# Attention B's transposes and value products moved in their blocks, and two edits in the feed-forward

## The chip, the cores and the metric

The kernel runs on one core of a Trainium2 chip. The metric is the device time of one execution in microseconds (us). Three runs of the kernel before took 2405.22 us in the median (2400.92 to 2405.32).

The engines each work through their own instructions in order and wait for each other by semaphores: TensorE (PE; its weight loads are listed apart as PEld), VectorE (DVE), ScalarE (ACT), GpSimd (POOL) and SyncE (SP), which here only issues DMAs.

## The reference

The input is x with 8 sequences of 512 tokens of 256 numbers, float32, so 4096 tokens or 32 tiles of 128. Four layers are applied one after another, each as x = x + layer(layernorm(x)): attention A, a feed-forward, attention B, and the same feed-forward with the same weights.

```python
# attention B: 16 heads of 16 numbers, over one sequence of 512
scores = einsum('bihd,bjhd->bhij', q, k) / sqrt(16) + bias[h, i - j]
out = einsum('bhij,bjhd->bihd', softmax(scores, axis=-1), v) @ W_out + b_out
# feed-forward: one shared expert, two of eight routed experts per token
shared = (silu(x @ Ws1) * (x @ Ws3)) @ Ws2
h = silu(einsum('td,edf->tef', x, We1)) * einsum('td,edf->tef', x, We3)
out = (shared + einsum('tef,efd,te->td', h, We2, w)) / 3
```

Attention A has the same size and is not touched by the change.

## The kernel before

The four layers are built one after another (`build_attention_a`, `build_ffn`, `build_attention_b`, `build_ffn`), each with its own tiles and semaphores and a barrier behind it.

**Attention B** works on one tile of 128 query tokens at a time, 32 in all. A tile has 16 blocks, one per head. All engines run the same loop, `step(i, k)` over tile i, with eight tiles written out in the loop's body (`run`, L841), and inside it blocks s = 0 to 15. What an engine does in a block is fixed by numbers in a table (L858 to L864): `PE_QK = 1` says that TensorE does the projection of q and k in block 1, and so on. The order within a block is that of the code. There is no other planner: an engine is as far as its queue and its waits let it be.

In block s of tile i:

- TensorE computes the scores of head s (`scores`, L1307), 128 queries by 512 keys, into one of three banks. It waits for VectorE to have read the head three before.
- VectorE (`add_bias`, L1153) adds the position bias, writes the sum to `e_t` (a ring of eight heads) and takes the row's extremum.
- ScalarE (`exp`, L1063) turns it into exponentials in place.
- TensorE transposes the exponentials of an older head, four blocks of 128 by 128 (`transpose_e`, L1315), the head `LAG` = 5 blocks back, as the last thing in its block. Even heads go to bank ET[0], odd ones to ET[1]; a transpose waits until the head two before it was copied from the same bank.
- ScalarE copies even heads from ET[0] to `e_T`, in odd blocks, ahead of its exponential (`copy_et`, L1072); VectorE copies odd heads from ET[1], in odd blocks, behind its bias addition (`copy_et`, L1163). In block s VectorE copies head s - 6.
- Four heads form a group. When all four are copied, TensorE multiplies them with the values (`values`, L1327, 16 x 4 small matmuls in 32 columns each). `PE_PV` = 11 puts group 0 in block 11, group 1 in block 15, groups 2 and 3 in blocks 3 and 7 of the next tile. ScalarE copies the result (`copy_o`, L1079), group 0 in block 12.

Beside this TensorE prepares the tile four ahead and finishes the tiles two and three behind, in the blocks of the table: q/k projection in block 1 (`project_qk`, L1256), the transposes of the normalised attention result in 3 (`transpose_out`, L1340), of the next x in 5 (`transpose_x`, L1246), the output product in 6 (`output`, L1347), transposes of the value products in 8 (`transpose_o`, L1334), the value projection in 10 (`project_v`, L1268) and the four sets of transposes of q and k in blocks 10, 12, 13 and 15 (`transpose_parts`, L1292, n = 0 to 3). They share two banks, M[0] and M[1]:

- `transpose_x` writes M[0] and waits until VectorE has added the bias to the q/k projection there (`add_qk`, L1131, in VectorE's block 3).
- set n = 2 waits for ScalarE's copy of set 0 (`copy_t`, L1058, in ScalarE's block 9, behind that block's exponential); set n = 3 waits for VectorE's copy of set 1 (`copy_t`, L1145, in VectorE's block 13, behind the copy of an odd head).
- the first scores of every fourth tile wait for ScalarE's copy of set 3 (block 14), since a new sequence's keys begin there.

VectorE's other work has blocks too: the statistics of a coming x in 1 (`statistics`), the residual in 7, the division in 8, the bias of v in 10.

**The feed-forward** first runs the shared expert over 16 pairs of tiles in four slices each, 64 steps q. TensorE does in step q the two up products (L2302) and the down product of step q - 2 (`shared_down`, L2316). The down results of a tile lie in one of three banks. VectorE adds the finished tile to the residual (`add_residual`, L2015), in front of its product of step q (`shared_hid`), where q % 4 = 2; the first down product of a pair waits for the residual of the tile three before. SP stores each residual and loads the next. Between, VectorE, POOL and TensorE work out the routing.

Then the routed experts go over 71 tiles of rows gathered by expert. POOL gathers rows four tiles ahead (L1828) and adds each finished tile to the output by a scatter (L1840); a scatter waits for the one before it. The weights of four experts lie in a ring of four slots. When an expert is done, SP loads the expert four later into its slot (`replace_expert`, `load_expert`): one DMA of 2 MB for the up weights, one of 1 MB for the down weights, and signals it when both have landed (`signal_expert`).

Of the kernel before, what the change touches and what calls it, by code (L numbers as in the profile page):

```python
# [4 lines left out]
F32 = mybir.dt.float32  # L5
# [5 lines left out]
P = 128  # L11
D = 256
KD = D // P
# [729 lines left out]
def build_attention_b(nc, x_in, W_qkv, b_qkv_d, W_out, b_out, x_out, ext_d):  # L743

    N = TILES
    with ExitStack() as ctx:
# [111 lines left out]
        LAG = 5  # L858
        PE_QK, PE_OUT, PE_XT, PE_WO, PE_OT, PE_V = 1, 3, 5, 6, 8, 10
        PE_T = {10: 0, 12: 1, 13: 2, 15: 3}  # L860
        PE_PV, ACT_O = 11, 12
# [185 lines left out]
        def _(act):  # L1047
# [47 lines left out]
            def step(i, k):  # L1095
                for s in range(16):
                    if (s - LAG) % 2 == 0 and has(16 * i + s, LAG):
                        copy_et(i, s - LAG)
                    g = group_of(s, ACT_O)
                    if g is not None and has(4 * i + g, 0):  # L1100
                        copy_o(i, g, k)
                    exp(i, s)
                    if s == ACT_OUT and has(i, 3):
                        copy_o_T(i - 3)
                    if s == ACT_XT:
                        copy_xn_T(i + AHEAD + 1, k + AHEAD + 1)
                    if s in ACT_T:
                        copy_t(i + AHEAD, k + AHEAD, ACT_T[s])
# [10 lines left out]
        def _(dve):  # L1119
# [86 lines left out]
            def step(i, k):  # L1206
                for s in range(16):
# [3 lines left out]
                    if (s - LAG) % 2 == 0 and has(16 * i + s, LAG + 1):  # L1211
                        copy_et(i, s - LAG - 1)
# [22 lines left out]
        def _(pe):  # L1235
# [130 lines left out]
            def step(i, k):  # L1366
                m = i + AHEAD
                for s in range(16):
# [20 lines left out]
                    if has(16 * i + s, LAG):  # L1389
                        transpose_e(i, s - LAG)  # L1390

            run(pe, step)
            for s in range(-LAG, 0):
                transpose_e(N, s)
            for group in (4 * N - 2, 4 * N - 1):
                values(group, group)
# [20 lines left out]
FF = 512  # L1417
# [35 lines left out]
def build_ffn(nc, tag, x_in, Wg, Ws1, Ws3, Ws2, up_d, down_d, x_out, rows_d):  # L1453
# [4 lines left out]
    with ExitStack() as ctx:  # L1458
# [133 lines left out]
        w_loaded = [sem(f"w_loaded{i}") for i in range(SLOTS)]  # L1592
        experts_ready = sem("experts_ready")
# [45 lines left out]

        def load_expert(eng, e):  # L1640
# [9 lines left out]
        def _(sp):  # L1650
# [26 lines left out]
            def signal_expert(e):  # L1677
                sp.wait_ge(w_loaded[e % SLOTS], 2 * 16 * (e // SLOTS + 1))
                sp.nop(nofuse=True).then_inc(experts_ready, 1)

            def replace_expert(e):

                end = sp.value_load(ends_int[0:1, e - SLOTS:e - SLOTS + 1], min_val=0, max_val=SLOT_TILES)
                wait_apart(sp, y_ps, end + STEPS)
                load_expert(sp, e)
# [274 lines left out]
        def _(dve):  # L1960
# [175 lines left out]
            for q in range(STEPS):  # L2136
                if q >= KF + LAG and q % KF == LAG:
                    u = (q - LAG) // KF - 1
                    add_residual(GT * u)
                    add_residual(GT * u + 1)  # L2140
                shared_hid(q)
# [370 lines left out]
```

## Time and profile before

| | before |
|---|---|
| median of 3 runs | 2405.22 us |
| the profiled execution | 2402.14 us |
| its span, first to last instruction | 2400.4 us |
| mean granted TensorE clock | 0.973 |
| PE busy | 2235.5 us (93%) |
| PEld busy | 1761.8 us (73%) |
| DVE busy | 1655.8 us (69%) |
| ACT busy | 1356.4 us (57%) |
| POOL busy | 1227.2 us (51%) |

The profiled execution is one run among others; its time is the span and what lies around it. Busy time counts an engine's instructions and not its waits. A busy PE is not a PE at its peak: its matmuls are pipelined, and their ends are modelled, so that neighbours overlap in the listing. What a change is worth is read from the stage that it is in. Attention B's scores run from about 1103 to 1812 us of the span; the second feed-forward follows up to the end.

### The profile page before, as it was taken

To read this page: it belongs to the slowest core of one execution; us is meant where nothing else is said; L and a number is where in the kernel's file an instruction comes from. 1 tells how busy PE (TensorE), PEld (TensorE's weight loads), DVE (VectorE), ACT (ScalarE), POOL (GpSimd) and SP (SyncE) were. 2 spreads that over 40 slices of the span, in tenths; PEclk is the share of its full clock that TensorE was granted. 3 is DMA by queue.
4 is the path that set the end of the run, shared out by engine and by line. 5 is a ranking of instruction groups with operands and counts; after the bars stand their busy time and mean duration, and the time that the engine had idled before them with its cause. 6 is when DMAs were issued, how large, how long until landed. Compare 5 with 4: busy or idle time off the path is not lost. (4 is left out here: it accounts for less than half of the span.)

```text
span 2400.4 us, 63509 instructions
## 1 busy us (share of the span) xinstructions
PE 2235.5 (93%) x17580; PEld 1761.8 (73%) x17581; DVE 1655.8 (69%) x4290; ACT 1356.4 (57%) x3083; POOL 1227.2 (51%) x1539
## 2 busy tenths in 40 slices
PE   7999999879999999957999999998997999999997
PEld 4555555369988888835777777777775999888886
DVE  7999999766754444536888887887885676544443
ACT  5999999754233223315777777777774533222222
POOL 5788888551635556654333433433333243555564
PEclk9999999989999999988999999999998999999999
DMA  4777777653545443333111111111113354444432
GB/s 126 186 194 193 186 193 192 155 175 114 174 112 134 121 103 55 55 101 115 45 44 47 38 44 42 44 44 38 48 44 95 116 170 168 105 102 108 100 55 42
DMA packets 229027, 253.38 MB, mean 106 GB/s; under 512 B 24322, under 2 KB 195074, under 8 KB 224706
## 3 DMA queue, kind: packets, MB, share of 16 engines
q1 hardware_dynamic: 196770, 194.58, 28.2%
q0 software_dynamic: 27264, 37.46, 9.6%
q10 hardware_dynamic: 4800, 18.88, 2.1%
q8 instruction: 108, 1.77, 0.3%
q14 instruction: 85, 0.70, 0.1%
HBM read 134.62 MB, written 82.41 MB: 90 GB/s over the span
## 5 line engine op out<-in xcount | busy, mean ns | idle before, releaser
L2392 PE MATMUL f_bank<-f_ring,f_late_r 128*128 x1704 | 459.1, 405 | 3.5 <-issue 3.5
L1153 DVE CUSTOM_DVE_ANT_0 ab_e_t<-ab_s,ab_toep 128x512 f32<-128x512 f32 x512 | 346.9, 688 | 130.7 <-PE ab_s L1307 129.9
L1063 ACT ACTIVATE ab_e_t<-ab_e_t,ab_neg_max 128x512 f32<-128x512 f32 x512 | 363.3, 721 | 23.1 <-DVE ab_neg_max L1153 22.5
L435 ACT ACTIVATE aa_e_t<-aa_s,aa_neg_max 128x512 f32<-128x512 f32 x512 | 349.8, 708 | 32.7 <-DVE aa_neg_max L512 32.1
L512 DVE TENSOR_REDUCE aa_neg_max<-aa_s 128x1 f32<-128x512 f32 x512 | 333.2, 677 | 20.6 <-PE aa_s L640 18.6
L2392 PEld LDWEIGHTS f_bank<-f_ring,f_late_r 128*128 128x128 f32 x1704 | 301.3, 189 | 60.1 <-issue 6.5
L1315 PE MATMUL ab_et<-ab_ident_r,ab_e_t 128*128 128x128 f32 x2048 | 319.2, 279 | 21.6 <-DVE ab_e_T L1163 19.1
L989 POOL TENSOR_SCALAR ab_parts<-ab_qk 128x512 fp32r<-128x512 f32 x68 | 100.6, 1497 | 446.1 <-DVE ab_qk L1131 446.0
L1315 PEld LDWEIGHTS ab_et<-ab_ident_r,ab_e_t 128*128 128x128 f32 x2048 | 231.3, 141 | 91.7 <-ACT ab_e_t L1063 41.8
L1928 ACT ACTIVATE f_gate<-f_bank 128x512 f32<-128x512 f32 x142 | 84.9, 598 | 356.8 <-PE f_bank L2392 356.8
L2213 DVE TENSOR_TENSOR f_hid_T_low<-f_bank,f_hid_T_high 128x512 fp32r<-128x512 f32 x142 | 98.2, 691 | 261.6 <-ACT f_hid_T_high L1939 261.6
L1307 PE MATMUL ab_s<-ab_k_T,ab_q_apart 128*128 128x512 f32 x512 | 248.2, 486 | 16.0 <-DMA ab_q_apart<-ab_q_T 8.2
L640 PE MATMUL aa_s<-aa_qk_T,aa_k_T 128*128 128x512 f32 x512 | 246.9, 517 | 3.9 <-ACT aa_e_t L435 3.2
L1072 ACT ACTIVATE ab_e_T<-ab_et 128x512 f32<-128x512 f32 x256 | 153.2, 598 | 139.0 <-PE ab_et L1315 139.0
L2302 PE MATMUL f_bank<-f_ring,f_shared_w 128*128 128x256 f32 x1536 | 211.0, 287 | 6.5 <-DVE f_hid L2001 3.3
L2302 PEld LDWEIGHTS f_bank<-f_ring,f_shared_w 128*128 128x128 f32 x1536 | 195.5, 193 | 7.7 <-DVE f_hid L2001 3.8
L1828 POOL DMA_INDIRECT f_late<-token_rows,f_idx_get x142 | 144.0, 1014 | 97.4 <-POOL f_idx_get L1826 97.4
L640 PEld LDWEIGHTS aa_s<-aa_qk_T,aa_k_T 128*128 128x128 f32 x512 | 91.5, 189 | 137.1 <-issue 74.0
L1163 DVE COPY ab_e_T<-ab_et 128x512 f32<-128x512 f32 x256 | 175.6, 686 | 2.5 <-PE ab_et L1315 2.5
L2414 PE MATMUL f_bank<-f_ring,f_hid_T_high 128*128 x1136 | 170.1, 292 | 1.5 <-ACT f_hid_T_high L1939 1.5
L1840 POOL DMA_INDIRECT out_x<-f_late,f_idx_add x71 | 113.9, 1605 | 101.1 <-DMA out_x<-f_late,f_idx_add 54.8
L1840 POOL DMA_INDIRECT after_f<-f_late,f_idx_add x71 | 113.2, 1594 | 102.4 <-DMA after_f<-f_late,f_idx_add 60.6
(249 smaller groups left out, 4687.8 us busy)
## 6 DMA issues: line engine op xcount, KB each, us to landing
f_ring<-experts_up SPq DMA_DIRECT2D x10, 2048.0 KB, 8.2
ab_q_apart<-ab_q_T SPq DMA_DIRECT2D x66, 256.0 KB, 3.9
aa_k_T<-aa_qk_T SPq DMA_DIRECT2D x128, 128.0 KB, 2.5
experts_up<-aa_w_split SPq DMA_DIRECT2D x32, 512.0 KB, 3.4
f_ring<-experts_up ACTq DMA_DIRECT2D x6, 2048.0 KB, 8.7
f_ring<-experts_down SPq DMA_DIRECT2D x10, 1024.0 KB, 11.0
token_rows<-f_xn_all SPq DMA_DIRECT2D x16, 518.0 KB, 9.2
aa_w_raw<-in_L_ffn_We SPq DMA_DIRECT2D x32, 256.0 KB, 2.7
```

Of the source, the lines that this page charges most:

```text
L435: nc.scalar.activation(e_t[:, g, e, :], S[e][:], ACT.Exp, bias=shift, scale=-1.0, accum_out=den[:, g, e:e + 1]).then_inc(exp_done, 1)
L512: nc.vector.tensor_reduce(neg_max[:, 4 * (g % 2) + e:4 * (g % 2) + e + 1], S[e][:], AX.X, ALU.min)\
L640: nc.tensor.matmul(S[e][:], k_T[:, p, e, g * P:(g + 1) * P], qk_T[:, p, e, :, :].rearrange("p c r -> p (c r)"), start=True, stop=True).the ...
L1063: nc.scalar.activation(e_t[:, q, :], e_t[:, q, :], ACT.Exp, bias=neg_max[:, q:q + 1], scale=-1.0)\
L1153: nc.vector.tensor_tensor_reduce(out=e_t[:, s % 8, :], in0=S[(k * 16 + s) % 3][:], in1=toep[:, s, at:at + SEQ], scale=1.0, scalar=3.0e38, ...
L1163: nc.vector.tensor_copy(e_T[:, g % 2, s % 4, :, :], psum_heads(ET[1][:])).then_inc(et_by_dve, 1)
L1307: nc.tensor.matmul(S[(k * 16 + s) % 3][:], q_apart[:, k % 2, s, :], k_T[:, k // IB % 2, s // 2, :], start=True, stop=True).then_inc(s_done, 1)
L1315: last = nc.tensor.transpose(ET[s % 2][:, c * P:(c + 1) * P], e_t[:, s % 8, c * P:(c + 1) * P], ident[:])
L1840: pool.indirect_dma_start(out=x_out[:, :], in_=y_t[:, r, :], in_offset=None, compute_op=ALU.add, out_offset=bass.IndirectOffsetOnAxis(ap=i ...
L2302: last = nc.tensor.matmul(bank[:, 0:PAIR], shared_w[:, up_block(k, w_part, col + f * P)], xn_T(x_part, k, u), start=w_part + x_part + k == ...
L2392: last = nc.tensor.matmul(bank[:], x_T_parts[x_part][:, p, k, :], ring[:, slot, up_weights(k, w_part, col)], start=x_part + w_part + k == ...
L2414: last = nc.tensor.matmul(Y[p][:, 0:D], hid_T_parts[h_part][:, p, k * P:(k + 1) * P], ring[:, slot, down_weights(k, w_part)], start=h_part ...
```

## The change

In attention B the one lag becomes three: TensorE transposes the head six blocks back instead of five; ScalarE's and VectorE's copies stay in their blocks (`ACT_LAG` = 5; VectorE copied head s - 6 before and does so now). The value products move two blocks later, `PE_PV` 11 to 13: group 0 in block 13, groups 1 to 3 in blocks 1, 5 and 9 of the next tile. ScalarE's copy of their result stays in blocks 12, 0, 4 and 8. What is left after the loop is written out anew: ten blocks with three value products and six transposes.

In the feed-forward VectorE adds the residual one step earlier, behind the product of that step (q % 4 = 1) and no longer ahead of the next. The replaced experts' weights come in eight DMAs (four of 512 KB for the up weights, four of 256 KB for the down weights), of which two are under way at a time: each waits until the one two before it has landed.

```diff
@@ -855,10 +855,10 @@
 
 
 
-        LAG = 5
+        PE_LAG, ACT_LAG, DVE_LAG = 6, 5, 6
         PE_QK, PE_OUT, PE_XT, PE_WO, PE_OT, PE_V = 1, 3, 5, 6, 8, 10
         PE_T = {10: 0, 12: 1, 13: 2, 15: 3}
-        PE_PV, ACT_O = 11, 12
+        PE_PV, ACT_O = 13, 12
         ACT_OUT, ACT_XT = 2, 3
         ACT_T = {9: 0, 12: 2, 14: 3}
         DVE_STATS, DVE_QK, DVE_Y, DVE_O, DVE_V, DVE_T1 = 1, 3, 7, 8, 10, 13
@@ -1094,8 +1094,8 @@
 
             def step(i, k):
                 for s in range(16):
-                    if (s - LAG) % 2 == 0 and has(16 * i + s, LAG):
-                        copy_et(i, s - LAG)
+                    if (s - ACT_LAG) % 2 == 0 and has(16 * i + s, ACT_LAG):
+                        copy_et(i, s - ACT_LAG)
                     g = group_of(s, ACT_O)
                     if g is not None and has(4 * i + g, 0):
                         copy_o(i, g, k)
@@ -1208,8 +1208,8 @@
                     if isinstance(i, int) and i == 0 and s % 4 == 0:
                         dve.wait_ge(toep_loaded[s // 4], 2 * 16)
                     add_bias(i, k, s)
-                    if (s - LAG) % 2 == 0 and has(16 * i + s, LAG + 1):
-                        copy_et(i, s - LAG - 1)
+                    if (s - DVE_LAG) % 2 == 1 and has(16 * i + s, DVE_LAG):
+                        copy_et(i, s - DVE_LAG)
                     if s == DVE_O and has(i, 2):
                         divide(i - 2, k)
                     if s == DVE_T1:
@@ -1386,14 +1386,16 @@
                     g = group_of(s, PE_PV)
                     if g is not None and has(4 * i + g, 0):
                         values(4 * i + g, 4 * (k + BODY) + g)
-                    if has(16 * i + s, LAG):
-                        transpose_e(i, s - LAG)
+                    if has(16 * i + s, PE_LAG):
+                        transpose_e(i, s - PE_LAG)
 
             run(pe, step)
-            for s in range(-LAG, 0):
-                transpose_e(N, s)
-            for group in (4 * N - 2, 4 * N - 1):
-                values(group, group)
+            for s in range(PE_PV - 3):
+                g = group_of(s, PE_PV)
+                if g is not None:
+                    values(4 * N + g, 4 * N + g)
+                if s < PE_LAG:
+                    transpose_e(N, s - PE_LAG)
 
             wait(pe, t_by_act, 3 * (N + AHEAD))
             for j in (N - 2, N - 1):
@@ -1590,6 +1592,7 @@
         ids_ready = sem("ids_ready")
         routed = sem("routed")
         w_loaded = [sem(f"w_loaded{i}") for i in range(SLOTS)]
+        piece_loaded = [sem(f"piece_loaded{i}") for i in range(2)]
         experts_ready = sem("experts_ready")
         idx_get_ready = sem("idx_get_ready")
         x_loaded = [sem(f"x_loaded{r}") for r in range(4)]
@@ -1637,6 +1640,8 @@
 
             return s_raw(f)[:, 0:2 * D].rearrange("p (k g n) -> p k g n", k=KD, g=2)
 
+        PIECES = 2 * KD + KF
+
         def load_expert(eng, e):
             slot = ring[:, e % SLOTS, :].bitcast(F32)
             eng.dma_start(slot[:, 0:KD * 4 * FF].rearrange("p (k l n) -> p k l n", k=KD, l=2),
@@ -1675,14 +1680,32 @@
                                  xn_all[:, t:t + 4, :]).then_inc(rows_stored, 16)
 
             def signal_expert(e):
-                sp.wait_ge(w_loaded[e % SLOTS], 2 * 16 * (e // SLOTS + 1))
+                if e < SLOTS:
+                    sp.wait_ge(w_loaded[e % SLOTS], 2 * 16)
+                else:
+                    for a in range(2):
+                        sp.wait_ge(piece_loaded[a], 16 * (PIECES // 2 * (e - SLOTS + 1)))
                 sp.nop(nofuse=True).then_inc(experts_ready, 1)
 
             def replace_expert(e):
 
                 end = sp.value_load(ends_int[0:1, e - SLOTS:e - SLOTS + 1], min_val=0, max_val=SLOT_TILES)
                 wait_apart(sp, y_ps, end + STEPS)
-                load_expert(sp, e)
+                slot = ring[:, e % SLOTS, :].bitcast(F32)
+                for n in range(PIECES):
+                    if n > 1:
+                        sp.wait_ge(piece_loaded[n % 2], 16 * (PIECES // 2 * (e - SLOTS) + n // 2))
+                    part, half = n // 2, n % 2
+                    if part < KD:
+                        at = (2 * part + half) * 2 * FF
+                        rows = up_d[e * D + part * P:e * D + (part + 1) * P, half, :]
+                        sp.dma_start(slot[:, at:at + 2 * FF], rows).then_inc(piece_loaded[n % 2], 16)
+                    else:
+                        k = n - 2 * KD
+                        at = KD * 4 * FF + k * 2 * D
+                        rows = down_d[e * FF + k * P:e * FF + (k + 1) * P, :, :]
+                        sp.dma_start(slot[:, at:at + 2 * D], rows.rearrange("p l n -> p (l n)"))\
+                            .then_inc(piece_loaded[n % 2], 16)
 
             load_tokens(0)
             load_tokens(1)
@@ -2134,11 +2157,11 @@
             mean_and_var(3)
             low(1)
             for q in range(STEPS):
-                if q >= KF + LAG and q % KF == LAG:
-                    u = (q - LAG) // KF - 1
+                shared_hid(q)
+                if q + 1 >= KF + LAG and (q + 1) % KF == LAG:
+                    u = (q + 1 - LAG) // KF - 1
                     add_residual(GT * u)
                     add_residual(GT * u + 1)
-                shared_hid(q)
                 if q + 1 < KF:
                     shared_low(q + 1)
                 if q + 4 < PAIRS:
```

## Rows read from the trace of the kernel before

**Rows 1.** Busy time by stretch: length, PE, PEld, DVE, ACT, POOL, clock, DMA share, GB/s.

```profile
1300.00:1500.00 200.00, 190.51 (x2184) 153.98 (x2183) 163.14 (x426) 153.65 (x295) 73.71 (x72) 0.99 0.15 41
...
2100.00:2400.00 300.00, 280.79 (x1698) 242.05 (x1697) 139.30 (x393) 82.59 (x168) 171.51 (x225) 0.98 0.40 82
```

**Rows 2.** Timeline of PE, attention B: start, us, instruction, [idle before <- releaser].

```profile
1402.23 0.48 PE L1307 MATMUL ab_s<-ab_k_T,ab_q_apart 128*128 128x512 f32 x1
1403.33 0.63 PE L1315 MATMUL ab_et<-ab_ident_r,ab_e_t 128*128 128x128 f32 x4 [0.62 <-DVE ab_e_T L1163]
1404.04 0.46 PE L1292 MATMUL ab_m<-ab_ident_r,ab_parts 128*128 128x128 f32 x4
1404.43 1.08 PE L1327 MATMUL ab_o<-ab_e_T,ab_v_t 128*32 128x128 f32 x32
1405.44 0.66 PE L1315 MATMUL ab_et<-ab_ident_r,ab_e_t 128*128 128x128 f32 x4
1405.85 0.48 PE L1307 MATMUL ab_s<-ab_k_T,ab_q_apart 128*128 128x512 f32 x1
...
1406.53 0.48 PE L1307 MATMUL ab_s<-ab_k_T,ab_q_apart 128*128 128x512 f32 x1
1406.85 1.88 PE L1256 MATMUL ab_m<-ab_w_qkv,ab_xn_T 128*128 128x512 f32 x4
1408.56 0.60 PE L1315 MATMUL ab_et<-ab_ident_r,ab_e_t 128*128 128x128 f32 x4
...
1412.65 0.38 PE L1246 MATMUL ab_m<-ab_ident_r,ab_xn 128*128 128x128 f32 x2
...
1414.43 0.63 PE L1315 MATMUL ab_et<-ab_ident_r,ab_e_t 128*128 128x128 f32 x4
...
1427.79 0.48 PE L1307 MATMUL ab_s<-ab_k_T,ab_q_apart 128*128 128x512 f32 x1
```

**Rows 3.** Timeline of DVE in the same tile.

```profile
1402.50 0.69 DVE L1163 COPY ab_e_T<-ab_et 128x512 f32<-128x512 f32 x1
1403.10 0.68 DVE L1145 CAST ab_q_T<-ab_m 128x512 fp32r<-128x512 f32 x1
...
1407.89 0.68 DVE L1163 COPY ab_e_T<-ab_et 128x512 f32<-128x512 f32 x1
...
1409.64 0.69 DVE L1153 CUSTOM_DVE_ANT_0 ab_e_t<-ab_s,ab_toep 128x512 f32<-128x512 f32 x1 [0.41 <-PE ab_s L1307]
...
1411.47 0.68 DVE L1131 TENSOR_TENSOR ab_qk<-ab_m,ab_b_qkv 128x512 f32<-128x512 f32 x1
...
1413.60 0.69 DVE L1163 COPY ab_e_T<-ab_et 128x512 f32<-128x512 f32 x1
```

**Rows 4.** Timeline of ACT in the same tile.

```profile
1405.05 0.58 ACT L1058 ACTIVATE ab_k_T<-ab_m 128x512 fp32r<-128x512 f32 x1
1406.13 0.60 ACT L1072 ACTIVATE ab_e_T<-ab_et 128x512 f32<-128x512 f32 x1 [0.50 <-PE ab_et L1315]
```

**Rows 5.** Waits, 1940 to 2022 us: engine, waited for, us, times, longest.

```profile
PEld f_bank L2316 <- issue: 2.4, 6, 0.6
DVE f_x_r L2015 <- DMA f_x_r<-after_b: 2.3, 1, 2.3
PE f_bank L2316 <- DVE f_x_r L2015: 1.4, 6, 0.4
```

**Rows 6.** Busy time by stretch, at three loads of an expert's weights.

```profile
2130.00:2136.00 6.00, 5.11 (x31) 4.05 (x29) 2.60 (x7) 1.47 (x3) 1.79 (x2) 1.00 0.97 349
2177.00:2183.00 6.00, 4.57 (x28) 3.63 (x27) 2.15 (x7) 1.47 (x3) 1.80 (x2) 1.00 0.87 306
2224.00:2230.00 6.00, 4.17 (x21) 3.31 (x20) 2.05 (x5) 1.47 (x3) 1.81 (x2) 0.84 0.84 292
```

**Rows 7.** Timeline of POOL at one of these loads.

```profile
2124.38 1.60 POOL L1840 DMA_INDIRECT out_x<-f_late,f_idx_add  x1 [1.01 <-PE f_bank L2383]
...
2134.21 1.61 POOL L1840 DMA_INDIRECT out_x<-f_late,f_idx_add  x1 [6.06 <-DMA out_x<-f_late,f_idx_add]
```

## The prediction

> **What bounds the kernel now.** I read the busy time by stage first. In attention B (1300 to 1500 us) TensorE is busy 190.51 of 200 us, VectorE 163.14 and ScalarE 153.65 [rows 1]: TensorE sets the pace, and VectorE has 37 us over, about 4 us per tile of 21.94 us (from the first scores of one tile at 1405.85 to those of the next at 1427.79 [rows 2]). In the expert part of a feed-forward (2100 to 2400 us) TensorE is busy 280.79 of 300 us and the DMA engines 40% [rows 1]. Then I read the timelines of TensorE, VectorE and ScalarE beside each other through one tile of attention B [rows 2 to 4], to see for each of TensorE's waits which copy ended it; then the waits of the feed-forward [rows 5], and what happens where an expert's weights are loaded [rows 6, 7].
>
> What one tile shows: an undisturbed block takes 0.68 us (1405.85 to 1406.53), its exponentials' transposes start 0.32 after its scores (as the projection does at 1406.85), and the next scores start 0.41 after the transposes (1405.44 to 1405.85) [rows 2]. In block 14 the transposes come 1.10 us after the scores (1402.23, 1403.33), 0.14 after VectorE's copy of the head two back ended (1402.50 + 0.69) [rows 2, 3]. That is a wait of 1.10 - 0.32 = 0.78 us. In block 6 the transposes (1414.43) again stand 0.14 behind a copy's end (1413.60 + 0.69), behind the output product; I size this wait at 0.2 (bounds 0 and 0.4). So about 0.98 us per tile goes on waits that an older transpose would not have. 0.14 us from a copy's end to TensorE, and 0.69 us from the start of four transposes to the copy that waits for them (1405.44 to 1406.13 [rows 2, 4]), are the two latencies used below.
>
> **Attention B, part by part.** The number of instructions per tile is unchanged; only order and waits move. ScalarE keeps its lag of 5 and VectorE copies head s - 6 in odd blocks, as before. What is new: that head used to be transposed in block s - 1, and is now transposed in block s itself, behind everything else of that block. VectorE's queue is in order, so the copy holds back all that follows it. And the value products move from blocks 3, 7, 11, 15 to 1, 5, 9, 13, all odd, ahead of the very transposes that VectorE waits for.
>
> *Removed:* with transposes one block later the copy two back is older when it is needed; the 0.98 us go, if nothing takes their place.
>
> *Added, block 1 to block 5.* Block 1 on TensorE holds scores, the q/k projection (1406.85 to 1408.56, 1.71 us [rows 2]), now also a value product (1404.43 to 1405.44, 1.01, and about 0.14 more for changing over, an estimate), then the transposes. VectorE copies at 1407.89 today, 1.36 after the scores [rows 2, 3]; it will copy 0.32 + 1.71 + 1.15 + 0.69 = 3.87 after them. Behind that copy stand the statistics, two bias additions, the next copy, and the q/k bias addition, whose end frees the bank into which TensorE transposes the next x in block 5. On VectorE from that copy's start to the end of the q/k addition: 1411.47 + 0.68 - 1407.89 = 4.26, less the 0.41 in which it sat idle before the bias addition at 1409.64 [rows 3], 3.85. From the transposes of block 1 to the transposes of x: 0.69 + 3.85 + 0.14 = 4.68. TensorE reaches these today 4.09 after (1408.56 to 1412.65), and without the value product of block 3 after 4.09 - 1.15 = 2.94 [rows 2]. New wait: 1.74 us (bounds 1.4 and 1.9, by the change-over and the latencies).
>
> *Added, block 13 to block 15.* VectorE's copy in block 13 (1402.50) is followed by its share of the q/k transposes (1403.10, 0.68 [rows 3]); the fourth set of these transposes, in block 15 (1404.04 [rows 2]), waits for it. Now: 0.69 + 0.60 (1402.50 to 1403.10) + 0.68 + 0.14 = 2.11 from the transposes of block 13. TensorE gets there after 0.41 + 0.68 + 0.32 = 1.41. New wait 0.70 (0.5 to 0.9). Today the wait in block 14 covers most of it: what goes there is late here.
>
> *Added, smaller.* ScalarE copies an even head in block 9 before the first set of q/k transposes, and must now wait for block 10, which holds the value projection; the third set, in block 13, waits for that copy. I take 0.2 (0 to 0.4; the nearest row is the 0.14 of slack that a copy's end leaves elsewhere). At every fourth tile, 7 times, the first scores need ScalarE's copy of the fourth set (1405.05, 0.58 [rows 4]). The value product that lay between them is gone from block 15: the copy is done 0.69 + 0.58 + 0.14 = 1.41 after the transposes, the scores come 0.39 + 0.41 = 0.80 after (1404.04 to 1404.43, and the 0.41 above). 0.6 us, more if the exponential ahead of it is late; I take 1.0 (0 to 1.4), 7 us in all. After the loop three value products follow instead of two: 1 us.
>
> Sum: 1.74 + 0.70 + 0.2 - 0.98 = 1.66 per tile; 31 tiles, as the first has no older heads: 51 us. With 7 and 1: **59 us longer**.
>
> **Feed-forward.** *Residual sooner:* TensorE sat idle 1.4 us in 6 places for the residual addition, its weight loads 2.4 us at the same line [rows 5]. Done a step earlier, this goes: about 1.9 per feed-forward. VectorE now waits inside the step for the down product just ahead; that holds back statistics in the early steps, where I charge up to 1 us. One residual row came 2.3 us late by DMA [rows 5]; the stores ahead of it start sooner too, so most of that wait moves with it; I count a gain of 1. Net 2 us each, 4 for both (bounds -1 and 8).
>
> *Split loads:* the second to fourth replaced expert each held a scatter up. It normally starts 1.01 after the address copy; at 2134.21 it started 6.06 after [rows 7], and TensorE was busy only 5.11, 4.57 and 4.17 of 6 us in these stretches while the DMA engines stood at 84 to 97% [rows 6]: 0.89 + 1.43 + 1.83 = 4.15 us idle, about 8 for both feed-forwards, 12 with the half clock after the third. Eight pieces, at most two under way, leave less queued ahead of a scatter, but the same bytes cross more scatters, and POOL runs one scatter after another, so that small delays add up. I take 5 us saved (bounds: 12 saved, 6 lost). SP has nothing else queued there, and the slot is needed three experts later, so the load itself may be slower.
>
> The Trainium skill, "DMA: Bandwidth & Descriptors", section "Queues, rings and completion order", says that each DMA engine takes turns between queues packet by packet; by it the scatter has its turn beside a long load as beside a short one, the split saves nothing, and the sum is 5 us more. The row of 6.06 us does not look like turns taken from the start.
>
> **Sum.** The profiled execution took 2402.14 us (span 2400.4, 1.7 around it), 3.1 under the median of 2405.22. 2402.1 + 59 - 4 - 5 = 2452; against the median **2455 us**.
>
> **Rivals.** (1) *The waits are covered* (0.10): VectorE's 4 us of idle time per tile take up the later copies, and only the 0.98 us show: 2405.2 - 30 - 9 = 2366. For: the idle time is there. Against: it does not lie between block 1 and block 5, where 0.41 us is all [rows 3]. It decides at a bank freed within 2.94 us of block 1's transposes. (2) *The clock falls too* (0.12): in the stretch from 2224 us, with 1.83 us idle, the granted clock was 0.84, so part of it ran at 1.2 GHz; in the one from 2177, with 1.43 idle, it was 1.00 [rows 6]; no row shows what 1.74 in every tile does. 0.16 of 6 us is 1 us, in 31 tiles 31 to 50 more: about 2495. [...] (3) *The split saves nothing* (0.25): for it the unchanged bytes and POOL's serial scatters, against it the 84 to 97%; 2460. (4) *Attention's new and old waits cancel* (0.03): 2405. The forecast itself has 0.50.
>
> **How the numbers follow.** Low ends together: 31 x (1.4 + 0.5 + 0 - 1.2) = 22, no scores wait, less 4 and 12: about 2411. High ends: 31 x (1.9 + 0.9 + 0.4 - 0.8) = 74, with 10, 1, 1 and 6: about 2497. Range 2410 to 2497; it leaves out rival 1 and the upper half of rival 2. 0.2% (5 us) is what a measurement can tell. Faster 0.10 (rival 1), same 0.03, slower 0.87.
>
> **What would show it.** The tile's period near 23.6 us instead of 21.94; no wait in block 14; in block 1 VectorE idle some 2 us before its copy, for TensorE; TensorE waiting for the q/k addition ahead of the transposes of x, 1.7 us; 0.7 for VectorE's share before the fourth set; in the feed-forward no residual wait of TensorE, and scatter delays under 3 us. The prediction is wrong if the q/k addition is done before TensorE asks for its bank.

## The result, and the profile after

The changed kernel takes **2455.4 us** (median; 2455.18 to 2455.88) against 2403.07 for the kernel before on the same chip: a ratio of 1.022, interval 1.0202 to 1.0237. The forecast was 2455, in a range from 2410 to 2497. The span of the profiled execution went from 2400.4 to 2453.4 us: 53.0 longer.

By stage, between the starts of the same instructions in both traces: attention B, from its first scores to the second feed-forward's first shared step, takes 805.1 us instead of 742.2 (62.9 longer; forecast 59). The shared steps take 174.3 and 175.1 us instead of 178.0 and 177.7 (6.3 shorter; forecast 4), the experts 345.0 and 350.3 instead of 349.3 and 349.8 (3.8 shorter; forecast 5). The sum is good, but several of its terms are not. The first difference is firm: in five other traces with the old attention B that stage takes 740.8 to 743.1 us. The differences of a few us in the feed-forward are less so, as its stages vary by as much among traces of the same code (below).

From the pages: busy times of the changed kernel, then one group of instructions before the change and after it (busy and mean ns, then idle time before and what ended it):

```profile
PE 2246.2 (92%) x17580; PEld 1754.8 (72%) x17581; DVE 1646.5 (67%) x4290; ACT 1364.9 (56%) x3083; POOL 1227.0 (50%) x1539
...
L1163 DVE COPY ab_e_T<-ab_et 128x512 f32<-128x512 f32 x256 | 175.6, 686 | 2.5 <-PE ab_et L1315 2.5
...
L1163 DVE COPY ab_e_T<-ab_et 128x512 f32<-128x512 f32 x256 | 176.3, 689 | 144.0 <-PE ab_et L1315 143.4
```

VectorE's copy of the transposed exponentials now has 144.0 us of idle time ahead of it in all, waiting for TensorE, where it had 2.5. VectorE had spare time before as well; it now lies where it holds back VectorE's own queue. The same thing in one tile, on VectorE (timeline: start, us, instruction, idle time before and its releaser), to be read against [rows 3]:

```profile
1401.33 0.69 DVE L1153 CUSTOM_DVE_ANT_0 ab_e_t<-ab_s,ab_toep 128x512 f32<-128x512 f32 x1
...
1404.25 0.69 DVE L1163 COPY ab_e_T<-ab_et 128x512 f32<-128x512 f32 x1 [2.23 <-PE ab_et L1315]
1404.85 0.42 DVE L1123 BATCH_NORM_STATS2 ab_stats<-ab_x_t 128x6 f32<-128x256 f32 x1
1405.40 0.18 DVE L1126 BATCH_NORM_AGGREGATE ab_mean_var<-ab_stats 128x2 f32<-128x6 f32 x1
1405.70 0.69 DVE L1153 CUSTOM_DVE_ANT_0 ab_e_t<-ab_s,ab_toep 128x512 f32<-128x512 f32 x1
...
1407.54 0.68 DVE L1131 TENSOR_TENSOR ab_qk<-ab_m,ab_b_qkv 128x512 f32<-128x512 f32 x1
...
1421.31 0.69 DVE L1163 COPY ab_e_T<-ab_et 128x512 f32<-128x512 f32 x1 [1.02 <-PE ab_et L1315]
1421.92 0.68 DVE L1145 CAST ab_q_T<-ab_m 128x512 fp32r<-128x512 f32 x1
```

The copy of block 1 waits 2.23 us for transposes that TensorE issues behind the projection and the value product. All that follows is in order: statistics, two bias additions, the next copy, and only then the q/k addition (L1131), which ends at 1408.22. In block 13 the same: 1.02 us idle, then the cast (L1145).

TensorE at the other end of these two chains, two tiles later in the same kernel, against [rows 2]:

```profile
1447.89 0.48 PE L1307 MATMUL ab_s<-ab_k_T,ab_q_apart 128*128 128x512 f32 x1
1448.20 1.88 PE L1256 MATMUL ab_m<-ab_w_qkv,ab_xn_T 128*128 128x512 f32 x4
1450.01 1.08 PE L1327 MATMUL ab_o<-ab_e_T,ab_v_t 128*32 128x128 f32 x32
1451.03 0.66 PE L1315 MATMUL ab_et<-ab_ident_r,ab_e_t 128*128 128x128 f32 x4
...
1453.32 0.60 PE L1315 MATMUL ab_et<-ab_ident_r,ab_e_t 128*128 128x128 f32 x4
1453.93 0.50 PE L1307 MATMUL ab_s<-ab_k_T,ab_q_apart 128*128 128x512 f32 x1
1455.84 0.41 PE L1246 MATMUL ab_m<-ab_ident_r,ab_xn 128*128 128x128 f32 x2 [1.40 <-DVE ab_qk L1131]
...
1468.11 0.66 PE L1315 MATMUL ab_et<-ab_ident_r,ab_e_t 128*128 128x128 f32 x4
1468.52 0.48 PE L1307 MATMUL ab_s<-ab_k_T,ab_q_apart 128*128 128x512 f32 x1
1468.84 0.60 PE L1315 MATMUL ab_et<-ab_ident_r,ab_e_t 128*128 128x128 f32 x4
1469.19 0.47 PE L1307 MATMUL ab_s<-ab_k_T,ab_q_apart 128*128 128x512 f32 x1
1470.23 0.51 PE L1292 MATMUL ab_m<-ab_ident_r,ab_parts 128*128 128x128 f32 x4 [0.57 <-DVE ab_q_T L1145]
```

Three things are to be seen. The x transposes wait 1.40 us for the q/k addition. The fourth set of q/k transposes waits for VectorE's cast (0.57 us). And block 14 has no wait any more: the exponentials' transposes stand 0.32 us after the scores (1468.52, 1468.84), where they stood 1.10 us after them before. The first wait is there in every tile (waits: us in total, times, longest):

```profile
PE ab_m L1246 <- DVE ab_qk L1131: 44.3, 32, 1.4
```

One tile of the changed kernel (stretch, then its length, PE busy, PEld, DVE, ACT and POOL busy with instructions, granted clock, DMA share, GB/s):

```profile
1399.90:1423.64 23.74, 21.76 (x246) 17.17 (x246) 18.16 (x49) 17.57 (x34) 8.17 (x8) 1.00 0.15 40
```

The period is 23.74 us (forecast 23.60, before 21.94), and the granted clock stays at 1.00.

### The profile page after: what moved, and what is told of

Read it like the earlier page. It is cut to its first block and busy times, and to the rows that moved or that the text cites. A ratio compares the mean times of both kernels' runs of the same rounds, so it can differ in the third digit from the quotient of the medians.

```text
span 2453.4 us, 63581 instructions
## 1 busy us (share of the span) xinstructions
PE 2246.2 (92%) x17580; PEld 1754.8 (72%) x17581; DVE 1646.5 (67%) x4290; ACT 1364.9 (56%) x3083; POOL 1227.0 (50%) x1539
## 3 DMA queue, kind: packets, MB, share of 16 engines
q8 instruction: 106, 1.74, 0.3%
## 5 line engine op out<-in xcount | busy, mean ns | idle before, releaser
L1153 DVE CUSTOM_DVE_ANT_0 ab_e_t<-ab_s,ab_toep 128x512 f32<-128x512 f32 x512 | 338.4, 684 | 61.9 <-PE ab_s L1307 59.0
L1163 DVE COPY ab_e_T<-ab_et 128x512 f32<-128x512 f32 x256 | 176.3, 689 | 144.0 <-PE ab_et L1315 143.4
```

Of the source, the lines that this page charges most:

```text
L1153: nc.vector.tensor_tensor_reduce(out=e_t[:, s % 8, :], in0=S[(k * 16 + s) % 3][:], in1=toep[:, s, at:at + SEQ], scale=1.0, scalar=3.0e38, ...
```

## The experiments

The theory was: three changes of order lie on top of each other in attention B. An older transpose takes away the wait of block 14; a later copy on VectorE delays the q/k addition, and TensorE waits for it in block 5; the cast of block 13 comes late for block 15. The rivals were that the value products cost the time by themselves, and that the older transposes gain nothing.

**1. The q/k addition ahead of the copy.** The changed kernel, with the addition taken out of the queue behind the copy of block 1.

```diff
-        DVE_STATS, DVE_QK, DVE_Y, ... = 1, 3, 7, ...
+        DVE_STATS, DVE_QK, DVE_Y, ... = 1, 1, 7, ...
+                    if s == DVE_QK:
+                        add_qk(i + AHEAD)
                     if (s - DVE_LAG) % 2 == 1 and has(16 * i + s, DVE_LAG):
                         copy_et(i, s - DVE_LAG)
...
-                    if s == DVE_QK:
-                        add_qk(i + AHEAD)
```

> The changed kernel, with one edit: in block 1 VectorE adds the bias of the q/k projection ahead of its copy of the odd head, no longer in block 3 behind two more bias additions and a copy. Theory (the copy, now of a head transposed in the same block, holds back the addition that frees the bank for the transposes of x): TensorE's wait in block 5, 1.6 us of its 3.66, goes; the 0.26 us in block 4 and the 0.78 in block 15 stay; the tile's period falls from 23.74 to about 22.1 and the time by 31 x 1.6 = 50 us to about 2405. Rival (VectorE as a whole is late with its copies, and it matters little which of its instructions stands first): the wait only moves, period above 23.2, time above 2438.

Measured: 2405.1 us, 1.0007 (0.9996 to 1.0018). The period falls from 23.74 to 22.15. TensorE's timeline of this kernel:

```profile
1403.17 0.51 PE L1292 MATMUL ab_m<-ab_ident_r,ab_parts 128*128 128x128 f32 x4 [0.57 <-DVE ab_q_T L1145]
...
1410.61 0.50 PE L1307 MATMUL ab_s<-ab_k_T,ab_q_apart 128*128 128x512 f32 x1
1410.95 0.38 PE L1246 MATMUL ab_m<-ab_ident_r,ab_xn 128*128 128x128 f32 x2
```

The x transposes follow the scores by 0.34 us and wait for nothing. The wait for the cast is unchanged, 0.57, as this edit doesn't touch it. One moved addition gives back 50 us, 1.59 us per tile: by itself the wait in block 5 is nearly as large as the net loss of 1.80 per tile.

**2. The older transposes without the moved value products.** The changed kernel, with the value products where they were (and the code after the loop written to match).

```diff
-        PE_PV, ACT_O = 13, 12
+        PE_PV, ACT_O = 11, 12
```

> The changed kernel with the value products back in blocks 11, 15, 3 and 7; the transposes stay six blocks back. Theory (the lag alone sets VectorE's copy into the block of its transposes, and the value product in block 1 only makes that later): the wait in block 5 shrinks by the 1.15 us of a value product that again stands between, to about 0.6; the 0.7 us in block 15 stays, as the copy in block 13 still waits; no wait at every fourth tile; period 22.3, time about 2408. Rival (the move of the value products is the whole cost, an older transpose by itself only gains): no wait in blocks 5, 14 and 15, period 20.95, time about 2365.

Measured: 2419.6 us, 1.007 (1.005 to 1.009). The period is 22.59. Of the 1.80 us that a tile lost, 0.65 came with the transposes and 1.15 with the value products. TensorE's timeline of this kernel:

```profile
1403.98 0.51 PE L1292 MATMUL ab_m<-ab_ident_r,ab_parts 128*128 128x128 f32 x4 [0.56 <-DVE ab_q_T L1145]
...
1413.44 0.41 PE L1246 MATMUL ab_m<-ab_ident_r,ab_xn 128*128 128x128 f32 x2 [0.65 <-DVE ab_qk L1131]
```

Both waits are there without the moved products. My expectation missed by 12 us: the wait of block 5 was 0.84 (by the blocks' lengths, each from one head's scores to the next) where I had 0.6, and every fourth tile lost 0.5 where I had none. The rival, that older transposes by themselves gain, is out: they lose here, with VectorE's queue in its old order.

**3. All three VectorE items ahead of what delays them.** Experiment 1, with the statistics in block 2 and the cast in block 12.

```diff
-        DVE_STATS, ..., DVE_T1 = 1, ..., 13
+        DVE_STATS, ..., DVE_T1 = 2, ..., 12
```

> The changed kernel with three edits to VectorE's order: the q/k addition ahead of the copy in block 1, the statistics in block 2 instead of 1, its copy of the second set of q/k transposes in block 12 instead of 13. Theory (these three stand behind a copy that waits for its own block's transposes, and nothing else is late): the waits in blocks 4, 5 and 15 go, 0.26 + 1.6 + 0.78 = 2.65 us per tile; period 21.1, with some 1.1 us more at every fourth tile; time 2455 - 82 = 2373, below the kernel before. Rival (VectorE has too little time left, so that the waits come back in other blocks): period near 21.9, time about 2400.

Measured: 2375.4 us, 0.9877 (0.9858 to 0.9896). The period is 21.08, that is 0.86 less than before the change: what the older transposes are worth once these waits don't take their place (forecast 0.98). VectorE's new order without the older transposes was not run; the kernel before has no such wait in blocks 4, 5 and 15 that it could remove (0.68, 0.90 and 2.12 us, 1.15 of the last being a value product). TensorE's timeline of this kernel, blocks 14 and 15:

```profile
1413.90 0.48 PE L1307 MATMUL ab_s<-ab_k_T,ab_q_apart 128*128 128x512 f32 x1
1414.58 0.48 PE L1307 MATMUL ab_s<-ab_k_T,ab_q_apart 128*128 128x512 f32 x1
1414.90 0.46 PE L1292 MATMUL ab_m<-ab_ident_r,ab_parts 128*128 128x128 f32 x4
```

The fourth set follows the scores by 0.32 us: no wait. One is left: every fourth tile still loses 1.75 us in block 15, where the next tile's first scores wait for ScalarE's copy.

**4. The cast alone.** The changed kernel, with only the cast in block 12 (DVE_T1 from 13 to 12).

> The changed kernel with one edit: VectorE's copy of the second set of q/k transposes stands in its block 12, where no copy waits ahead of it, no longer in block 13. Theory (the wait in block 15 is a second, separate one): block 15 falls from 1.77 to 1.0 us, the wait in block 5 stays, 31 x 0.78 = 24 us less, of which the longer wait at every fourth tile (1.75 in place of 1.10 us) takes 4 back: about 2435. Rival (the tile is paced by VectorE, and what goes in block 15 comes back in block 5): 2455.

Measured: 2425.0 us, 1.0124 (1.0102 to 1.0146); the kernel before took 2396.8 in this set, so the ratio is what compares, and it is near the expected 1.013. The period is 22.97, 0.77 less than after the change; block 5 keeps its full length of 3.66. So the two waits add: 1.59 (experiment 1) and 0.77 here are 2.36 of the 2.66 between 23.74 and 21.08, and the rest fits the statistics: block 4 falls from 0.93 to 0.67 in experiment 3. They were not moved alone.

**5 to 7. The feed-forward by its parts.** The kernel before with both feed-forward edits, with the residual alone, and with the split loads alone.

> Attention B of the kernel before, the two edits in the feed-forward kept. Theory: attention B cost 63 us by the two traces and the feed-forwards gained 8 to 10, so about 2394. Rival (the two feed-forwards differ by chance between the profiles): 2403.

> The kernel before with one edit: the residual is added one step earlier; whole-expert loads and attention B as before. Theory (the 0.43 us that the down product waited for the residual go in some five steps of each feed-forward, and part is lost where a residual row comes late behind the stores of the gathered rows): by the two traces the 64 shared steps became 3.6 and 2.5 us shorter, so 2403 - 6 = 2397. Rival (the shortening comes from the loads, or is chance): 2403.

> The kernel before with one edit: the replaced experts' weights come in eight DMAs with two under way. Theory (several scatters are each held up by about 1 us in place of one by 3.4 to 5, and POOL passes every delay on): by the two traces the expert parts became 4.3 us shorter and 0.5 us longer, so 2403 - 4 = 2399. Rival (two under way are short enough a queue, the waits at the loads go): 2403 - 16 = 2387.

Measured: 2393.9 us, 0.9963 (0.9949 to 0.9977); 2399.1, 0.9982 (0.997 to 0.9993); 2398.6, 0.9979 (0.9969 to 0.9989). Each edit gains about 4 us, and together they give 9.6; within the intervals that is their sum.

**8. Smaller loads, one at a time.** Experiment 5, with the eight pieces of 512 and 256 KB, two under way, made 24 of 128 KB, one under way.

```diff
-        PIECES = 2 * KD + KF
+        PIECES = 8 * KD + 2 * KF
...
-                    if n > 1:
-                        sp.wait_ge(piece_loaded[n % 2], ...)
+                    if n > 0:
+                        sp.wait_ge(piece_loaded[0], 16 * (PIECES * (e - SLOTS) + n))
```

> Attention B of the kernel before, the changed feed-forward, with a replaced expert's weights in 24 DMAs of 128 KB, one at a time. Theory (what a scatter waits for is what is queued ahead of it, and the weights have some 100 us to come): each scatter is held up by less than 0.5 us, the waits at the loads go, 8 us more in the second and 4 in the first feed-forward than with eight pieces, so 2394 - 12 = 2382. Rival (the delay goes by the bytes that cross the scatters, or POOL's chain sums up many small delays): 2394 or more.

Measured: 2378.3 us, 0.9897 (0.9878 to 0.9916), some 16 us less than experiment 5. The scatters' first and last start give the length of the expert part (the columns: duration ns min/median/max, first and last start). The kernel before:

```profile
L1840 POOL DMA_INDIRECT after_f<-f_late,f_idx_add x71: 1567/1594/1647, 691.0 to 1044.4; - x71
L1840 POOL DMA_INDIRECT out_x<-f_late,f_idx_add x71: 1571/1605/1652, 2037.9 to 2391.9; - x71
```

The changed kernel:

```profile
L1863 POOL DMA_INDIRECT after_f<-f_late,f_idx_add x71: 1567/1595/1646, 688.3 to 1037.1; - x71
L1863 POOL DMA_INDIRECT out_x<-f_late,f_idx_add x71: 1571/1606/1652, 2091.6 to 2444.8; - x71
```

The small loads:

```profile
L1860 POOL DMA_INDIRECT after_f<-f_late,f_idx_add x71: 1567/1595/1647, 690.3 to 1032.9; - x71
L1860 POOL DMA_INDIRECT out_x<-f_late,f_idx_add x71: 1571/1605/1652, 2022.2 to 2365.8; - x71
```

From first to last scatter: 353.4 and 354.0 us before, 348.8 and 353.2 after the change, 342.6 and 343.6 with small loads. The eight pieces of the changed kernel helped one feed-forward and, in this trace, hardly the other; 24 pieces helped both by 10. Both size and number under way changed here; which of them does it was not taken apart.

**9. The stores of gathered rows spread out.** Experiment 5, with SP's eight stores of the token rows issued one beside each of eight residual loads, in place of all eight in a row. SP's signal for the first expert moves behind the last of them.

```diff
-            def store_rows():
+            def store_rows(t):
...
                 if t == 18:
-                    store_rows()
+                    sp.wait_ge(rows_ready, 1)
+                if 18 <= t < 26:
+                    store_rows(4 * (t - 18))
+                if t == 26:
                     signal_expert(0)
```

> Attention B of the kernel before, the changed feed-forward, and the eight stores of the gathered rows no longer issued in one go between two residuals but one behind each of eight residual loads. Theory (the late residual row in the step at 2024 us waits for these 4 MB, 23 us from its own store to its landing, and now also holds up the hot tiles that are queued behind it): the steps of 5.65 and 5.46 us become 2.49, 3 us in each feed-forward, so 2394 - 6 = 2388. Rival (the row is late for another reason, or each residual now waits a little): 2394.

Measured: 2381.8 us, 0.9901 (0.9885 to 0.9918): 12 us less than experiment 5, twice what I expected. The shared steps fall from 177.8 and 177.8 to 173.1 and 171.2 us, and the residual row that came late by DMA [rows 5] is gone from the waits. Why twice: I had priced the wait by the changed kernel's trace, where the step with the wait takes 5.65 and 5.46 us and the step behind it the usual 2.49. In experiment 5's trace the step behind is slow too. The two steps in the second feed-forward, first in experiment 5, then in the changed kernel (columns as for the tile above):

```profile
1961.98:1968.56 6.58, 3.37 (x23) 2.84 (x22) 2.36 (x10) 0.44 (x2) 2.44 (x4) 0.96 0.29 86
1968.56:1972.32 3.76, 3.76 (x23) 3.76 (x22) 2.57 (x12) 1.22 (x3) 1.58 (x3) 0.62 0.26 85
...
2023.92:2029.38 5.46, 3.20 (x23) 2.69 (x22) 2.22 (x10) 0.45 (x2) 2.29 (x4) 1.00 0.29 90
2029.38:2031.87 2.49, 2.49 (x22) 2.49 (x22) 2.49 (x11) 1.06 (x3) 1.73 (x3) 1.00 0.17 48
```

In experiment 5 TensorE waits 3.1 us in the first of these steps, and the granted clock of the next is 0.62, so that most of it ran at 1.2 GHz; in the changed kernel it waits 2.2 us, and the clock stays at 1.00. With the stores spread both steps take 2.49 us, 5.2 and 5.4 us less in the two feed-forwards. This wait was in the kernel before already (steps of 5.14 and 3.69 us); the change only moved it.

**10 and 11. All together.** Experiment 3 with 8 and 9, and the fourth set of transposes moved to block 14 with its copy on ScalarE ahead of that block's exponential; then the same with that copy at the head of block 13 and the copy of the value products in block 14. The cut shows the second; in the first `ACT_O` stays 12, and the copy stands in block 14.

```diff
-        PE_T = {10: 0, 12: 1, 13: 2, 15: 3}
+        PE_T = {10: 0, 12: 1, 13: 2, 14: 3}
...
-        PE_PV, ACT_O = 13, 12
+        PE_PV, ACT_O = 13, 14
...
+                    if s == 13:
+                        copy_t(i + AHEAD, k + AHEAD, 3)
```

> The changed kernel with all that the runs before point to: VectorE's q/k addition ahead of its copy in block 1, statistics in block 2, its copy of the second set in block 12; the fourth set of q/k transposes in block 14 and ScalarE's copy of it ahead of that block's exponential; the stores of the gathered rows one by one; an expert's weights in 24 DMAs one at a time. Theory (these are separate waits, so their gains add): 2375 for attention B's three, less 12 for the stores, 16 for the loads and 12 for the wait at every fourth tile, 2335. Rival (the gains overlap or the fourth set becomes late in block 14): 2350 or more.

Measured: 2351.3 us, 0.9805 (0.9784 to 0.9825), 16 us above my figure, and 21 by the ratio, as the kernel before took 2396.8 in this set. Most of the miss lies in attention B: it takes 724.4 us, 1.6 more than in experiment 3, where I had counted on 12 less. The fourth tile's loss fell from 1.75 to 1.43 only. TensorE's timeline of experiment 10 shows who was late:

```profile
1336.44 0.60 PE L1317 MATMUL ab_et<-ab_ident_r,ab_e_t 128*128 128x128 f32 x4
1338.22 0.50 PE L1309 MATMUL ab_s<-ab_k_T,ab_q_apart 128*128 128x512 f32 x1 [1.18 <-ACT ab_k_T L1058]
```

and ScalarE's why:

```profile
1334.85 0.28 ACT L1079 ACTIVATE ab_o_sb<-ab_o 128x128 f32<-128x128 f32 x1
1335.03 0.71 ACT L1063 ACTIVATE ab_e_t<-ab_e_t,ab_neg_max 128x512 f32<-128x512 f32 x1
1335.64 0.59 ACT L1058 ACTIVATE ab_k_T<-ab_m 128x512 fp32r<-128x512 f32 x1
1336.40 0.60 ACT L1072 ACTIVATE ab_e_T<-ab_et 128x512 f32<-128x512 f32 x1 [0.17 <-PE ab_et L1317]
1336.89 0.71 ACT L1063 ACTIVATE ab_e_t<-ab_e_t,ab_neg_max 128x512 f32<-128x512 f32 x1
1337.51 0.59 ACT L1058 ACTIVATE ab_k_T<-ab_m 128x512 fp32r<-128x512 f32 x1
```

The set's transposes had ended about 1336.2; its copy runs at 1337.51, behind a copy of exponentials and an exponential. It is the mistake of the change again, on another engine: I had moved the producer and not looked at what stood ahead of the consumer in its queue.

> The kernel with all mendings, with two more moves in ScalarE's queue: its copy of the fourth set of q/k transposes stands at the head of block 13, ahead of the copy of an even head, and its copies of the value products stand in blocks 14, 2, 6 and 10, two later, as the value products themselves. Theory (the 1.43 us at every fourth tile are ScalarE's queue: it waits in block 12 for the value product of block 13, and the fourth set's copy stands behind that and two more waits): the wait falls to 0.3 us or less, 7 x 1.2 = 8 us, from 0.980 to 0.977 of the kernel before. Rival (the first scores of a sequence wait for something else as well, the moved q or VectorE's set): 1.4 us as before, 0.980.

Measured: 2345.7 us against 2404.7, 0.9765 (0.9745 to 0.9785), where 0.977 was expected. The fourth tile's loss is gone (block 15 takes 0.68 us there). Block 0 became 0.12 us longer in nearly every tile. This kernel beats both: 59 us less than before the change, 110 less than after it.

## Why the prediction came out, step by step

**Block 1 to block 5** (forecast 1.74 us per tile). The mechanism is the one forecast, and experiment 1 shows it: without the copy ahead of the addition the wait is gone. From the transposes of block 1 to those of x: 4.81 us (1451.03 to 1455.84), forecast 4.68. VectorE's copy stands 3.86 us after the scores of block 1, forecast 3.87. The cost is 1.87 in all, of which 0.26 lies in block 4 and 1.61 in block 5. The 0.26 was a step left out: the scores of block 5 come 0.61 after the transposes ahead of them (1453.32, 1453.93) and not 0.35, since VectorE's bias additions are late too. By the forecast's own reckoning TensorE would have waited that much longer in block 5 otherwise, so the sum hardly feels it.

**Block 13 to block 15** (forecast 0.70). From the transposes of block 13 to the fourth set: 2.12 us (1468.11 to 1470.23), forecast 2.11. Block 15 grew by 0.78 beside its unstalled 0.99. Experiment 4 confirms it alone: 0.77.

**The removed waits** (forecast 0.98). Block 14 lost 0.82 of its 1.50 us (forecast 0.78). Block 6 lost 0.07, where I had 0.2: a copy's end 0.14 ahead of the transposes [rows 2, 3] looked like a wait, and mostly was not one. The third set in block 13 waits about 0.1, where I had 0.2. These two errors cancel. Block 10 lost 0.08 that I had not counted.

**Every fourth tile** (forecast 1.0). 1.10 in five tiles. At the two ends of the loop's body, where TensorE has a gap of its own of nearly 5 us, block 15 grew by 0.65 and 0.36 only.

**Sum for attention B.** 31 times 1.80 is 56, five fourth tiles 5.5, the four tiles at the loop's ends 2.3, and the work after the loop 1.9 (forecast 1). Against that the first tile became 1.8 us shorter, which I had at nothing, and the two behind it lost 0.7 less than the others. Together 62.9; forecast 59. The missing 4 us are 31 times 0.14, the difference of the periods; the other errors cancel.

**Residual sooner** (forecast 4 us saved). By the lengths of the shared steps some 6 us were saved in this pair of traces, 3.7 by the time of experiment 6 (interval 1.7 to 7.2). All three terms had the wrong size. TensorE's residual waits [rows 5] went, as forecast, but that was worth some 4.2 us in each feed-forward, where I had 1.9: a step with such a wait was 0.43 longer, and the rows begin at 1940 us, behind two of these steps. The early steps, which I charged with up to 1 us, lost only 0.1 each (3.78 against 3.67 in steps 6 and 10). For the row that comes late by DMA I counted a gain of 1: it was a loss of 0.5 in the first feed-forward and 1.8 in the second. The clock blurs the total: with this edit and the stores in a row, the shared steps of one feed-forward take 172.7 us in experiment 4's trace, at a granted clock of 0.99, and 179.2 in experiment 3's, at 0.97. The changed kernel's waits from 1985 to 2060 us:

```profile
DVE f_x_r L2038 <- DMA f_x_r<-after_b: 3.2, 1, 3.2
PE f_bank L2374 <- DVE f_late_r L2118: 2.2, 1, 2.2
```

VectorE waits 3.2 us for the row, longer than the 2.3 before, since it asks sooner while SP's stores of the token rows are still under way. And the addition now stands ahead of the tables of token places (`hot_tiles`, L2116 and L2118) that TensorE's `place_tokens` (L2374) needs: TensorE waits 2.2 us there. I had named the queue of SP and not the queue of VectorE behind the moved step. Experiment 9 takes the late row away.

**Split loads** (forecast 5 us saved). About 4 were, in this trace nearly all in the first feed-forward. Seven other traces with these eight pieces take 347.2 to 351.0 us from the first to the last scatter there (353.4 before) and 350.0 to 353.2 in the second (354.0 before): the second gains less, and not always little. At a load in the second (POOL's timeline of the changed kernel):

```profile
2131.97 1.61 POOL L1863 DMA_INDIRECT out_x<-f_late,f_idx_add  x1 [1.02 <-DMA out_x<-f_late,f_idx_add]
...
2137.61 1.60 POOL L1863 DMA_INDIRECT out_x<-f_late,f_idx_add  x1 [1.83 <-DMA out_x<-f_late,f_idx_add]
...
2142.71 1.61 POOL L1863 DMA_INDIRECT out_x<-f_late,f_idx_add  x1 [1.33 <-DMA out_x<-f_late,f_idx_add]
...
2148.81 1.61 POOL L1863 DMA_INDIRECT out_x<-f_late,f_idx_add  x1 [2.33 <-DMA out_x<-f_late,f_idx_add]
...
2192.58 1.60 POOL L1863 DMA_INDIRECT out_x<-f_late,f_idx_add  x1 [4.67 <-DMA out_x<-f_late,f_idx_add]
```

In place of one scatter that starts after 6.06 us of idle time on POOL [rows 7], three in a row start after 1.33 to 2.33, where 1.01 is normal, and one at a later load after 4.67: more than the 3 us late that I had set as a mark. Many small delays in place of few long ones, the way in which I had said it could fail, held the gain down.

**The rivals.** (1) The waits are covered: not in this kernel. Experiment 3 shows what it takes: three items moved on VectorE. Then the time is 2375, 9 above the 2366 of the rival, mostly for the wait at every fourth tile. (2) The clock falls too: it did not. The granted clock is 1.00 through tiles that wait 1.4 us each (the row of a tile above), and 0.98 over the whole stage, before and after. The Trainium skill, "TensorE: Matmul & The Clock Gate", section "HAM oscillation — how this bites in real kernels", describes longer waits than these, for a DMA, in each pass of a loop, with the slow clock paid each time. These tiles have no wait of that length. A longer one, of 3.1 us in the feed-forward, did have a step at the lower clock behind it (experiment 9). (3) The split saves nothing: false as a whole (experiment 7, 0.9969 to 0.9989), nearly true of the second feed-forward in the changed kernel's trace. The Trainium skill, "DMA: Bandwidth & Descriptors", section "Queues, rings and completion order", has the DMA engines take turns between queues packet by packet; if that alone settled it, 24 pieces would give the scatter no more than eight, and experiment 8 gained 16 us by them. The measurement decides: how the load is cut and paced matters here. (4) Cancelling waits: experiment 1 gives that time, 2405, only by a further edit.

**What the sum owed to luck.** The forecast was 50 us more than before, and 52.4 were measured; the 2455 was met to the microsecond because the kernel before took 2.2 us less here than in the runs that the sum started from. The attention part was 4 us too low; the feed-forward part was met within 1 us, but by terms that were off by up to 5 us on either side. The range's lower end left out half of its own bound: with the 8 us of the residual in place of 4 it is 2407, not 2411. Nothing hangs on that.

## What to carry to other kernels

A step that is made later for one consumer is later for all: follow each in-order queue behind the instruction that now waits, to the next point where the bounding engine asks for something, and compare the two times from a common start. If the consumer moves ahead of the late item in its queue, the change that lost 52 us gains 28 (the feed-forward's edits are in both numbers); the edit was not bad, its neighbours were not moved with it. Background loads beside a serial chain of transfers did best here when they were small and one at a time. Judge them by the chain's own rhythm (here the scatters' 4.78 us), as nearly every delay in it is passed on.

## What the runs showed of the hardware

Scatters on POOL start 4.78 us apart (median; 4.47 at the least), so that hardly any delay is made up for: 70 such distances are 335 us. The part took 353 and 354 us before and 343 with small loads, so of the 18 us beside the rhythm more than half was delay by the loads as they were; what the other 8 are was not taken apart. At the end of the body of attention B's loop TensorE stood still 4.79 us with nothing that the profile shows to wait for, in the changed kernel:

```profile
1475.99 0.79 PE L1307 MATMUL ab_s<-ab_k_T,ab_q_apart 128*128 128x512 f32 x1 [4.79 <-issue]
```

It is there before the change as well (6.15 and 6.50 us for the two blocks that hold it, 6.80 and 6.86 after). No run tried what it consists of.
